# A two-layer token tower: set-up work moved between engines, the feature table and the split activations kept in on-chip memory

### What is the reference?

```python
h = tok(x)                                   # features, (64, 256, 256)
h = h + attn0(layernorm(h))
h = h + ffn0(layernorm(h))
h = h + attn1(layernorm(h))
h = h + ffn1(layernorm(h))

def tok(values):                             # 8 consts, 56 features
    mask = (values > 0); n = clip(values, 1); r = log(n)
    theta = consts * n % (2 * pi); phi = PHI * n % (2 * pi)
    raw = [r*sin(theta)*cos(phi), r*sin(theta)*sin(phi), r*cos(theta),
           sin(theta), cos(theta), sin(phi), cos(phi)]      # for each const
    return (raw @ W.T + b) * mask

def attn0(x):                                # q = k = v = x, causal
    return softmax(mask(x @ x.T / sqrt(16))) @ x

def act_qdq(x):                              # one scale for the whole tensor, 16 bits
    scale = max(abs(x)) / 32767
    return round(x / scale) * scale

def ffn0(x):                                 # weights: 4 bits, blocks of 32 (dequant)
    x = act_qdq(x)
    up, gate = act_qdq(x @ dequant(w_up).T), act_qdq(x @ dequant(w_gate).T)
    gate = act_qdq(gate * round16(sigmoid(gate)))
    return act_qdq(gate * up) @ dequant(w_down).T

def attn1(x):                                # keys limited to the 64 of best k . w_score
    q, k, v = proj(x); idx = top_k(k @ w_score, 64)
    return softmax(q @ k[idx].T / 4) @ v[idx] @ Wo.T

def ffn1(x):                                 # mixes each token with the one before
    xr, xk = mu_r * x + (1 - mu_r) * prev(x), mu_k * x + (1 - mu_k) * prev(x)
    return sigmoid(xr @ W_r.T) * (relu(xk @ W_k.T) ** 2 @ W_v.T)
```

### What does the change do?

- Set-up computes the angles first, and each of the three weight quantisations stands between two rounds of their reduction. ScalarE turns the rounded integers back into floats and applies the power-of-two scale, GpSimd multiplies by the block scales and makes two of the seven kinds of feature.
- The feature table is no longer stored; the first attention copies a batch from it on GpSimd. One transpose and one product, with a block-diagonal token weight `tok_both`, stand where there were two of each.
- In the first attention the inverse square root of the variances is one `pow` on GpSimd instead of eleven VectorE operations, and `added(this, 0)` comes ahead of `norm1`.
- The gate phase splits each batch once, into `x_hi` and `x_lo` that stay on chip; SiLU and product read them. The order of the three products of a pair changes. In SiLU `sq` shares the memory of `sig`.
- The weights Wo, W_r, W_k and W_v are loaded and transposed in the ranking phase.

```diff
-                sp.wait_ge(feats_ready, 1)
-                sp.dma_start(G.feats.rearrange("b p x -> p b x"),
-                             feats[:].rearrange("p (b k) f -> p b (k f)", k=KT)).then_inc(feats_out, 16)
-                sp.wait_ge(feats_out, 16)
                 sp.wait_ge(bias_in, 16)
+                sp.wait_ge(act_ev, 1)
+                sp.wait_ge(both_zero, 1)
+                for kt in range(KT):
+                    sp.dma_start(G.tok_both[64 * kt:64 * kt + RAW + 1, kt], G.tok_wT[:]).then_inc(both_in, 16)
+                sp.wait_ge(both_in, 16 * KT)
...
-                g.memset(feats[:], 0.0).then_inc(feats_zero, 1)
+                g.memset(feats[:, :, RAW + 1:64], 0.0).then_inc(feats_zero, 1)
+                g.memset(G.tok_both[:], 0.0).then_inc(both_zero, 1)
...
+                for i in range(3):
+                    pool.wait_ge(rounded, i + 1)
+                    w = ffn_nat[i][:].rearrange("p (b k) -> p b k", k=QBLK)
+                    g.tensor_tensor(w, w, blk_s[i][:].unsqueeze(2).broadcast_to([P, nblk, QBLK]), ALU.mult).then_inc(w_ready, 1)
+                pool.wait_ge(wmax_ready, 3)
                 g.partition_all_reduce(wall[:], wmax[:], P, RMAX).then_inc(wall_ready, 1)
+                pool.wait_ge(ftmp_ready, 1)
+                by_k = [feats[:].rearrange("p c f -> p f c")[:, i:RAW:NFEAT, :] for i in range(NFEAT)]
+                g.tensor_tensor(by_k[5], msk[:].unsqueeze(1).broadcast_to([P, NCONST, NTILE]),
+                                sin[:, NCONST, :].unsqueeze(1).broadcast_to([P, NCONST, NTILE]), ALU.mult).then_inc(pool_feats, 1)
+                g.tensor_tensor(by_k[6], msk[:].unsqueeze(1).broadcast_to([P, NCONST, NTILE]),
+                                cos[:, NCONST, :].unsqueeze(1).broadcast_to([P, NCONST, NTILE]), ALU.mult).then_inc(pool_feats, 1)
+                pool.wait_ge(pool_feats, 2)
...
-                for n, (_, how) in enumerate(jobs):
+                def evicted(n):
                     act.wait_ge(turned, n + 3)
-                    half = 0.5 if n == first_split - 1 else 1.0
-                    nc.scalar.mul(how[1], bank[:, n % 8, :], half).then_inc(act_ev, 1)
+                    nc.scalar.copy(jobs[n][1][1], bank[:, n % 8, :]).then_inc(act_ev, 1)
+                for n in range(first_split):
+                    evicted(n)
+                for i in range(3):
+                    act.wait_ge(int_ready, i + 1)
+                    nc.scalar.copy(ffn_nat[i][:], ffn_int[i][:]).then_inc(rounded, 1)
...
+                act.wait_ge(pow2_ready, 1)
+                for i in range(3):
+                    nc.scalar.activation(ffn_nat[i][:], ffn_nat[i][:], ACT.Copy, scale=pow2[:, i:i + 1]).then_inc(ws_ready, 1)
+                for n in range(first_split, len(jobs)):
+                    evicted(n)
...
-                for step in (2.0**20, 2.0**10, 1.0):
+                for i, step in enumerate((2.0**20, 2.0**10, 1.0)):
                     steps.after(v.tensor_scalar(q, a, 1.0 / turn / step, ROUND, ALU.mult, ALU.add))
                     steps.after(v.tensor_scalar(q, q, ROUND, None, ALU.subtract))
                     for part in float_parts(turn, 8, 3):
                         steps.after(v.scalar_tensor_tensor(a, q, -part * step, a, ALU.mult, ALU.add))
+                    if i == 0:
+                        dve.wait_ge(nat_in, 16 * 4)
+                    w = ffn_nat[i][:].rearrange("p (b k) -> p b k", k=QBLK)
+                    qi = ffn_int[i][:].rearrange("p (b k) -> p b k", k=QBLK)
+                    steps.after(v.tensor_reduce(blk_s[i][:], w, AX.X, ALU.max, apply_absolute_value=True))
+                    steps.after(v.tensor_scalar(blk_s[i][:], blk_s[i][:], 1.0 / 7.0, 1e-12, ALU.mult, ALU.max))
+                    steps.after(v.reciprocal(blk_r[:], blk_s[i][:]))
+                    v.tensor_tensor(qi, w, blk_r[:].unsqueeze(2).broadcast_to([P, nblk, QBLK]), ALU.mult).then_inc(int_ready, 1)
+                    dve.wait_ge(int_ready, i + 1)
...
+                for i in range(3):
+                    dve.wait_ge(w_ready, i + 1)
+                    v.tensor_reduce(wmax[:, i:i + 1], ffn_nat[i][:], AX.X, ALU.max, apply_absolute_value=True).then_inc(wmax_ready, 1)
...
+                v.tensor_copy(f[:, RAW, :], msk[:]).then_inc(ftmp_ready, 1)
+                dve.wait_ge(wall_ready, 1)
+                steps.after(v.tensor_scalar(wall[:], wall[:], 1e-30, None, ALU.max))
+                steps.after(v.tensor_scalar(wall[:].bitcast(I32), wall[:].bitcast(I32), 0x7F800000, None, ALU.bitwise_and))
+                steps.after(v.tensor_scalar(G.w_unscale[:], wall[:], 2.0**-14, None, ALU.mult))
+                v.reciprocal(pow2[:], G.w_unscale[:]).then_inc(pow2_ready, 1)
                 steps.after(v.tensor_tensor(by_k[0], ftmp[:], cp, ALU.mult))
                 steps.after(v.tensor_tensor(by_k[1], ftmp[:], sp_, ALU.mult))
                 steps.after(v.tensor_tensor(by_k[2], wide(lnr[:]), ct, ALU.mult))
-                for i, ap in ((3, st), (4, ct), (5, sp_), (6, cp)):
+                for i, ap in ((3, st), (4, ct)):
                     steps.after(v.tensor_tensor(by_k[i], wide(msk[:]), ap, ALU.mult))
-                v.tensor_copy(f[:, RAW, :], msk[:]).then_inc(feats_ready, 1)
+                for n, (_, how) in enumerate(jobs):
+                    if how[0] == "split":
+                        dve.wait_ge(act_ev, n + 2)
+                        v.tensor_tensor(how[2], bank[:, n % 8, :], how[1], ALU.subtract).then_inc(dve_ev, 1)
...
-                def load(at):
-                    wait(sp, S["featT_turned"], at.count(1, -1))
-                    sp.dma_start(feat[:, at.slot, :], at.of(G.feats)).then_inc(S[f"feat_in{at.slot}"], 16)
...
+                def feat_copied(at):
+                    wait(pool, S["featT_turned"], at.count(1, -1))
+                    pool.sem_inc(S["pool_waited"], 1)
+                    g.tensor_copy(feat[:, at.slot, :], at.columns(G.feats, KT * 64)).then_inc(S[f"feat_in{at.slot}"], 1)
...
+                def roots(n, i0, i1):
+                    wait(pool, S["var_ready"], n)
+                    c = slice(i0 * KT, i1 * KT)
+                    g.tensor_tensor(norm.y[:, c], norm.var[:, c], power[:, c], ALU.pow).then_inc(S["root_ready"], 1)
+                def body(at):
+                    has_this = at.j is not None or at.off < NB
+                    has_second = at.j is not None or at.off + 2 < NB
+                    has_last = at.j is not None or at.off > 0
+                    if has_this:
+                        h1_copied(at)
+                    roots(at.count(1, 3), 0 if has_last else 1, 2 if has_second else 1)
+                    if at.j is not None or at.off + 4 < NB:
+                        feat_copied(at.plus(4))
...
-                    for kt in range(KT):
-                        ins = turn(psB[0:RAW + 1, kt, 0:P], feat[:, at.slot, kt * 64:kt * 64 + RAW + 1], G.ident[:])
-                    ins.then_inc(S["featT_turned"], 1)
+                    turn(psB[:, 0, 0:P], feat[:, at.slot, :], G.ident[:]).then_inc(S["featT_turned"], 1)
...
                 def tokens(at):
                     wait(pe, S["featT_ready"], at.count(1, 1))
-                    for kt in range(KT):
-                        ins = mm(psB[:, kt, :], featT[:, kt, :], G.tok_wT[:], start=True, stop=True)
-                    ins.then_inc(S["h0_summed"], 1)
+                    mm(flat(psB[:]), featT[:], flat(G.tok_both[:]), start=True, stop=True).then_inc(S["h0_summed"], 1)
...
                     if has_next:
+                        wait(dve, S["root_ready"], at.count(1, 2))
                         norm0(nxt)
...
-                    if has_last or has_second:
-                        norm.roots(steps, v, 0 if has_last else 1, 2 if has_second else 1)
-                    if has_last:
-                        norm1(last)
+                    variances(0 if has_last else 1, 2 if has_second else 1)
                     if has_this:
                         added(this, 0)
                     if has_last:
+                        wait(dve, S["root_ready"], at.count(1, 3))
+                        norm1(last)
                         x2_largest(last)
...
-def ffn_products(mm, summed, out, w_hi, w_lo, x_hi, x_lo):
+def ffn_products(at, mm, summed, out, w_hi, w_lo, G):
+    x_hi, x_lo = (at.columns(x, DH * T).rearrange("p (a b) -> p a b", a=DH) for x in (G.x_hi, G.x_lo))
     for t in range(FT):
         n = 0
         for dh in range(DH):
-            for w, x in ((w_hi, x_hi), (w_hi, x_lo), (w_lo, x_hi)):
+            for w, x in ((w_hi, x_hi), (w_lo, x_hi), (w_hi, x_lo)):
...
-def split_high(at, act, a, S, G, xhl):
-    wait(act, S["summed"], at.count(3, -3))
-    a.copy(xhl[:, at.slot, 0].rearrange("p a b -> p (a b)"), at.columns(G.xi, DH * T)).then_inc(S["hi_ready"], 1)
-def split_low(at, dve, v, S, G, xhl):
-    wait(dve, S["hi_ready"], at.count(1, 1))
```

(118 more changed lines are left out.)

39 lines of the change are left out of this document (11 added, 28 removed).

### Where does the old version spend its time?

One profiled execution on the slowest core, in us unless ns is written; L12 is line 12 of the kernel. 1 busy time (PEld: TensorE's weight loads), 2 busy tenths in 40 slices (PEclk: granted clock), 3 DMA queues, 4 the chain that ended last, 5 costly groups with the idle time before them and its releaser, 6 DMA issues. The chain is left out here.

```text
span 3526.6 us, 103077 instructions
## 1 busy us (share of the span) xinstructions
PE 3091.0 (88%) x37267; PEld 2439.3 (69%) x37267; DVE 2859.7 (81%) x5693; ACT 2142.3 (61%) x3298; POOL 524.4 (15%) x346
## 2 busy tenths in 40 slices
PE   1699999999799888878879999999279999999998
PEld 1466556555688777757768888888257777777776
DVE  8577777777666799978877888888779998998996
ACT  1688888888555677768864444444135555555554
POOL 1000000000000277710001111111001111111111
PEclk6799999999999999999999999999689999999999
DMA  1211111111477688878886777776123333333331
GB/s 49 70 47 48 52 47 47 47 47 46 156 253 259 248 321 321 321 270 321 322 299 209 243 244 244 244 244 235 60 100 114 107 107 107 108 113 115 110 107 57
DMA packets 191452, 569.31 MB, mean 161 GB/s; under 512 B 21793, under 2 KB 60066, under 8 KB 191394
## 3 DMA queue, kind: packets, MB, share of 16 engines
q1 hardware_dynamic: 191394, 568.55, 45.7%
HBM read 278.01 MB, written 290.46 MB: 161 GB/s over the span
## 5 line engine op out<-in xcount | busy, mean ns | idle before, releaser
L741 ACT ACTIVATE a_e<-a0ps_scores 128x768 f32<-128x768 f32 x512 | 386.6, 807 | 63.9 <-PE a0ps_scores L628 59.8
L896 PE MATMUL pps_ps<-p_xhl,w_upT_hi 128*128 128x256 f16 x1536 | 258.2, 275 | 64.2 <-DVE p_xhl L911 64.0
L896 PE MATMUL sps_ps<-s_xhl,w_upT_hi 128*128 128x256 f16 x1536 | 258.0, 274 | 58.2 <-DVE s_xhl L911 58.2
L1348 PE MATMUL dps_down<-w_downT_hi,d_ohl 128*128 128x256 f16 x1536 | 276.0, 275 | 15.1 <-DVE d_ohl L1492 15.1
L896 PE MATMUL gps<-g_xhl,w_gateT_hi 128*128 128x256 f16 x1536 | 254.8, 274 | 13.6 <-DVE g_xhl L911 13.6
L2014 DVE RECIPROCAL b_rec<-bps_sums 128x512 f32<-128x512 f32 x64 | 214.9, 3358 | 33.6 <-DVE b_x L494 25.5
L1136 POOL TENSOR_TENSOR s_gs<-s_gi,s_sq 128x1536 int32<-128x1536 int32 x64 | 221.2, 3457 | 103.3 <-DVE s_sq L1115 103.3
L643 PE MATMUL a0ps_values<-a_e,a_xv 128*32 128x256 f32 (+1 forms) x4096 | 220.8, 333 | 0.2 <-ACT a_e L741 0.2
L896 PEld LDWEIGHTS pps_ps<-p_xhl,w_upT_hi 128*128 128x128 f16 x1536 | 146.0, 98 | 98.5 <-ACT p_ui L1209 49.2
L1348 PE MATMUL dps_down<-w_downT_lo,d_ohl 128*128 128x256 f16 x768 | 211.2, 275 | 0.0
L896 PE MATMUL sps_ps<-s_xhl,w_upT_lo 128*128 128x256 f16 x768 | 210.7, 274 | 0.0
(11 more groups left out here) (276 smaller groups left out, 8353.7 us busy)
## 6 DMA issues: line engine op xcount, KB each, us to landing
gate_dram<-g_gate SPq DMA_DIRECT2D x64, 768.0 KB, 3.6
s_gate<-gate_dram SPq DMA_DIRECT2D x64, 768.0 KB, 4.9
gated_dram<-s_gs SPq DMA_DIRECT2D x64, 768.0 KB, 3.6
p_gs<-gated_dram SPq DMA_DIRECT2D x64, 768.0 KB, 5.0
prod_dram<-p_prod SPq DMA_DIRECT2D x64, 768.0 KB, 3.7
d_prod<-prod_dram SPq DMA_DIRECT2D x64, 768.0 KB, 5.8
kv_dram<-d_kv SPq DMA_DIRECT2D x64, 768.0 KB, 3.6
b_kv<-kv_dram SPq DMA_DIRECT2D x64, 768.0 KB, 4.8
```

Of the source, the lines that this page charges most:

```text
L741: a.activation(e[:, n % 4], psS[:, 2 * pr:2 * pr + 2, 0:384], ACT.Exp, scale=ATT_SCALE).then_inc(S["exp_ready"], 1)
L896: ins = mm(out[:, t], w[:, dh, t * P:(t + 1) * P], x[:, dh, :], start=n == 0, stop=n == 3 * DH - 1)
L1348: ins = mm(psD[:, u, kt, :], ohl[:, u, part, t, cols], w[:, t, :], start=n == 0, stop=n == 3 * FT - 1)
```

### What were the times without the change?

| | before |
|---|---|
| median of 3 runs | 3528.23 us |
| profiled execution | 3528.36 us |
| its span | 3526.6 us |
| PE, DVE, ACT, POOL busy | 3091.0, 2859.7, 2142.3, 524.4 us |
| stretches by activity: set-up to 101.7 us; first attention; gate; SiLU; product | next to about 940; 1160; 1520; 1840 us |
| stretches after that: down; ranking; second attention | to about 2480; 2590; 3526 us |

### What happened to the run time?

Change in run time: -2.8%.

| | before | after |
|---|---|---|
| median | 3529.07 us (4 runs) | 3431.78 us (4 runs, 3425.55 to 3432.24) |
| ratio | | 0.972, 95% interval 0.9703 to 0.9737 |
| profiled execution | 3528.36 us | 3425.55 us |
| its span | 3526.6 us | 3423.8 us |

The kernel is 97 us faster by the medians.

The account below looks back on a forecast made before the run. Bounds by stage: VectorE in set-up and SiLU, TensorE and ScalarE in first attention, no full engine in product (DMA 0.88), TensorE in gate and down. 3528 - 19 - 12 - 12 - 49 = 3436 us, range 3402 to 3478.

Parts of the forecast that it names:

- Set-up, forecast -31 us: Set-up: VectorE's work ends 19 us earlier and the gap before the first attention loses 12 us.
- an earlier end of VectorE's work: Set-up: weight scaling, multiplication back to weights and two feature products leave VectorE, waits are filled; 87 to about 68 us, -19.
- the feature table that is no longer stored and loaded: End of set-up: the 14.5 us between store and first load shrink to a barrier of 2 to 3 us, -12.
- First attention, forecast -12 us: First attention, about 12.3 us a batch: TensorE and ScalarE lose about 0.2 us a batch, -12 over 64 batches.
- VectorE's eleven lost operations: First attention: VectorE loses about 2 us a batch but already waits 1.95 us for TensorE, so little shows.
- the 0.2 us a batch: First attention: TensorE and ScalarE each lose about 0.2 us a batch, -12 us over 64 batches.
- SiLU, forecast about -25 us: SiLU: split is 0.79 us of VectorE; batch falls from 4.9 to 4.5 us; -49 together with product.
- Product, forecast about -25 us: Product: TensorE's 0.79 us wait a batch for the split goes; batch taken as 4.5 us; -49 together with SiLU.
- its estimate for a full DMA: SiLU and product: at full DMA share a batch would take 4.9 x 0.88 = 4.3 us, so neither gain is whole.
- Gate, forecast 0: Gate stage: keeps its TensorE bound, so no gain was counted.
- Down, ranking and second attention, forecast 0: Later stages: down keeps its TensorE bound and the late weights hide behind the ranking; no change counted.
- The slower outcome that was named: Late pow on GpSimd adds 96 us, DMA at its 322 GB/s ceiling, middle stages give nothing: 3593 us; slower 0.03.

### Why the total was right and several of its terms were not

**The main cause.** The largest part of the gain comes from splitting the feed-forward's input once and keeping both halves on chip. With the gate, SiLU and product phases alone put back to a split of each batch in each phase, the kernel took 3480.2 us against 3431.8 us: 48.5 of the 97 us. (A new order of the products and one shared buffer in SiLU went back with them; their part was not measured.) In the product phase TensorE had waited 0.79 us in each batch for VectorE's part of the split (it computes the low half); with the split put back the wait returned (14.3 us over 18 batches) and the phase took 322.5 us instead of 290.6. Second is the first attention's one feature transpose and one token product in place of two of each, 26.7 us; third the set-up with the feature table kept on chip, 24.6 us by the profiles.

**Set-up, forecast -31 us, measured -24.6.** The forecast was 19 us from an earlier end of VectorE's work and 12 us from the feature table that is no longer stored and loaded. The mechanism was right: VectorE's work set the end and the stored table delayed the attention. The second part came out near: the gap behind VectorE fell from 14.3 us (87.4 to 101.7) to 1.1 us, 13.2 us. The mis-sized term was VectorE's end, taken as 68 us and measured as 76.0. The work that went to GpSimd was counted as removed, and it was overlooked that VectorE's instructions wait for GpSimd's. The three chained products of one round that reduces the angles took 6.60 us beside a GpSimd multiplication, 4.14 alone; the product that makes one kind of feature 3.82 instead of 1.90. With GpSimd's share put back on VectorE, VectorE ended at 74.1 us, so work handed to GpSimd was worth nothing. What helped besides the missing store was the first conversion of the token ids, which fell from 6.67 to 1.25 us because GpSimd no longer clears the whole table beside it, then the weight scaling that ScalarE took over and the waits that were filled; the last two were not separated.

The Trainium skill, page "SBUF — State Buffer", section "SBUF: two separate sides", says that VectorE and GpSimd share a pair of memory ports as an exclusive lock, which an instruction of VectorE with two on-chip inputs needs when GpSimd reads the on-chip memory too, and that the loser waits for the whole instruction. The trace agrees: the first of the three angle products starts 0.04 us ahead of GpSimd's multiplication and takes 1.36 us as usual, the second takes 3.81 us. By that rule the second and the third (1.38 us each with their gap) start when GpSimd's multiplication ends, 18.92 + 3.95 = 22.87 us, and end at 25.63; the trace has 25.48.

**First attention, forecast -12 us, measured -28.1.** It was right that VectorE's eleven lost operations would hardly show: with the inverse square roots put back on VectorE the stage took 791.2 us instead of 790.1. The mis-sized step is the 0.2 us a batch that TensorE and ScalarE were to lose by the joined transpose and product, a term for which the forecast named no row; it is 0.4. Matrix time of the token product barely changes (1.13 to 1.08 us a batch). Its weight loads fell from 0.67 to 0.30 us a batch, because one product of 512 columns needs half the loads of two of 256, and the transpose gives another 0.10 us. With the two transposes and two products put back alone, the stage took 817.8 us, against 818.2 before the change and 790.1 after it. How much of the 0.4 us the loads alone are was not tested.

**SiLU, forecast about -25 us, measured -11.5.** VectorE was full and lost 0.79 us a batch, but a loop took its place as the bound at 4.71 us a batch, not the 4.5 that was forecast: the load of a batch stands in SyncE's queue behind the wait for GpSimd's product of three batches earlier, then come the landing (5.2 us), two ScalarE passes (3.2), VectorE's (1.0), GpSimd's product (3.5) and the next issue, 12.9 us and some 1.2 us of hand-overs, three batches in about 14 us. With those loads issued from ScalarE's queue the batch took 4.56 us and the stage 9.4 us less. The step that failed was to bound the stage by VectorE and DMA alone. What stopped the gain at 4.56 us is GpSimd's product (3.45 us) and VectorE's conversion behind it taking turns, as read from that run's times.

**Product, forecast about -25 us, measured -33.1.** Here the wait for the split was the bound, it went, and the stage ran until DMA was nearly full: share 0.96, 4.40 us a batch where the forecast took 4.5 and its estimate for a full DMA (4.9 x 0.88) gave 4.3. Two transfers of 786,432 bytes in 4.40 us are 358 GB/s. The batches account for 0.47 x 63 = 30 us and the stage's two ends for the rest. That DMA is what ends the gain is not shown: this stage's loads too stand in SyncE's queue behind a wait, here for VectorE's product (59.7 of 88 us), three batches take 13.2 us, and the landing of a load grew from 5.0 to 6.6 us of that. No run moved these loads.

The Trainium skill, page "DMA: Bandwidth & Descriptors", section "Specifications", gives about 358 GB/s as the limit of device memory for one core, half of what a stack gives two. The product stage stands at that figure, with 354 and 359 GB/s in its two whole windows, but single slices of 2.2 us reach 416 GB/s, so that it is the limit met here is not shown.

**Gate, forecast 0, measured -6.5.** The forecast held that the gate stage keeps TensorE as its bound and so gains nothing. TensorE was busy for 86.2 of 88 us before and 88.0 after, so it had about 2% to give. The gain belongs to the changed feed-forward code, since it went away with the split put back (273.7 us, TensorE at 86.2 again). Whether the new order of the three products, or `low` standing ahead of `quantised` on VectorE, did it was not separated.

**Down, ranking and second attention, forecast 0, measured +1.** The loads and transposes of the late weights are hidden, as forecast.

**The sum.** The total came out 4 us from the median by luck, because errors cancelled: set-up and SiLU gave 20 us less than forecast, attention, gate and product 31 us more, and the profiled execution stands 6 us under the median. The slower outcome that was named, inverse square roots on GpSimd too late for the normalisation and DMA at its ceiling at 322 GB/s, did not come: DMA moved 336 and 359 GB/s, and VectorE still waits 2.31 us for TensorE behind its normalisation.

### What carries over to other kernels?

Work that each of several stages repeats on the same data costs a wait in each of them; doing it once pays until the next bound, so look for that bound (a DMA near full, or a load queued behind a wait for a result) before pricing the gain by the old wait. When matrix products are joined, count the weight loads as well as the columns. Work moved from VectorE to GpSimd is not removed from VectorE's time until the trace shows that neither waits for the other.

### What did the runs show of the hardware that was not expected?

- GpSimd's large instructions lengthen VectorE's beside them: 0.76 to 3.21 us for a clamp of 128x1152, 1.90 to 3.82 for a product of 128x1024, 989 to 1317 ns for the mean conversion in SiLU. In every such case of set-up VectorE's instruction ends within 0.2 us of GpSimd's end plus its usual length, so it waits and is not slowed. The first conversion of the token ids took 6.67 us beside a clearing of 6.92 us. It goes the other way too: GpSimd's multiplication took 2.77 us, and 3.95 us where a VectorE product had started 0.04 us ahead of it. VectorE's reductions of 128x1536 took 1.75 us either way.
- Executions of one kernel differ by up to 9 us (3455.41 to 3464.59), and the gate, SiLU and product stages hold much of the spread: 875.2 us in one profile and 883.9 us in another with the same code in them.
